# A transformer block on eight cores: early table load, GpSimd's weight splits later and in pieces, routing weights spread straight from SBUF, one multiplication by the gate

**Profiler page.** One profiled execution on the slowest core, in us unless ns is written; L12 is line 12 of the kernel. 1 busy time (PEld: TensorE's weight loads), 2 busy tenths in 40 slices (PEclk: granted clock), 3 DMA queues, 4 the chain that ended last, 5 costly groups with the idle time before them and its releaser, 6 DMA issues.

```text
span 118.2 us, 2099 instructions; the slowest of 8 cores (114.7 to 118.2 us)
## 1 busy us (share of the span) xinstructions
PE 96.8 (82%) x459; PEld 76.8 (65%) x459; DVE 84.5 (72%) x218; ACT 67.4 (57%) x138; POOL 49.9 (42%) x48
## 2 busy tenths in 40 slices
PE   0006893889999999959899998999997999999680
PEld 0006772257669789939688885778885888888470
DVE  0257779942475289775409999999837999989992
ACT  0334653183338949343179967392959898989000
POOL 5200589759999999000000075000003627096600
PEclk9999999999999999995557999999999999999999
DMA  1999930550434450000000000001894000000002
GB/s 27 208 261 314 329 139 3 175 177 3 144 93 143 161 177 0 8 0 0 0 0 0 0 0 3 8 0 40 188 310 178 0 0 6 0 0 6 0 0 89
DMA packets 4076, 9.42 MB, mean 80 GB/s; under 512 B 600, under 2 KB 1112, under 8 KB 4064
## 3 DMA queue, kind: packets, MB, share of 16 engines
q1 hardware_dynamic: 3472, 8.41, 23.2%
q0 software_dynamic: 160, 0.52, 1.5%
q10 hardware_dynamic: 432, 0.36, 1.3%
HBM read 9.01 MB, written 0.28 MB: 79 GB/s over the span
## 4 chain that ended last, share of the span: by engine, by line
PE 56%; DVE 16%; issue 11%; DMA 7%; ACT 5%; SPq 1%; DVEq 1%; ACTq 0%
PE bank L383 14%; PE bank L385 12%; PE bank L384 12%; PE bank L469 8%; DMA xn<-keys 7%; PE bank L378 5%; DVE ln_work L792 4%; DVE a_lo L921 4%; PE bank L485 2%; ACT probs L679 2%; PE bank L506 2%; DVE xn L936 1%; DVE pick L881 1%; SPq L279 1%; ACT xn L615 1%
## 5 line engine op out<-in xcount | busy, mean ns | idle before, releaser
L921 DVE TENSOR_TENSOR a_lo<-probs,a_hi 128x512 fp32r<-128x512 f32 x36 | 28.4, 818 | 0.3
L679 ACT ACTIVATE probs<-bank,cols_sb 128x512 f32<-128x512 f32 x36 | 24.1, 689 | 7.3 <-PE bank L385 4.8
L362 POOL TENSOR_TENSOR xn<-xn 128x512 f32<-128x512 f32 x6 | 10.9, 1824 | 26.1 <-DVE xn L936 25.8
L345 POOL TENSOR_TENSOR w_lo<-raw,w_hi 128x1024 fp32r<-128x1024 f32 x9 | 21.3, 2364 | 1.3
L343 POOL CAST w_hi<-raw 128x1024 fp32r<-128x1024 f32 x9 | 9.6, 1070 | 21.6 <-PE bank L385 21.5
L383 PE MATMUL bank<-a_hi,w_hi 128*128 128x512 f32 (+1 forms) x40 | 15.3, 382 | 2.5 <-DVE a_lo L921 1.6
L383 PE MATMUL bank<-h_hi,w_hi 128*128 128x512 f32 (+1 forms) x40 | 16.7, 417 | 0.3 <-ACT probs L679 0.3
L384 PE MATMUL bank<-h_lo,w_hi 128*128 128x512 f32 (+1 forms) x40 | 16.2, 404 | 0.0
L385 PE MATMUL bank<-h_hi,w_lo 128*128 128x512 f32 (+1 forms) x40 | 16.2, 404 | 0.0
L913 DVE CAST a_hi<-probs 128x512 fp32r<-128x512 f32 x18 | 11.2, 625 | 6.6 <-ACT probs L679 6.6
L384 PE MATMUL bank<-a_lo,w_hi 128*128 128x512 f32 (+1 forms) x40 | 14.8, 370 | 0.0
(11 more groups left out here) (119 smaller groups left out, 159.2 us busy)
## 6 DMA issues: line engine op xcount, KB each, us to landing
raw<-experts SPq DMA_DIRECT2D x9, 512.0 KB, 3.9
probsT<-route_scratch SPq DMA_DIRECT2D x8, 256.0 KB, 7.4
xn<-keys SPq DMA_DIRECT2D x4, 256.0 KB, 6.4
wmod_sb<-wmod POOLq DMA_DIRECT2D x1, 256.0 KB, 8.0
x_own<-own SPq DMA_DIRECT2D x1, 256.0 KB, 9.6
mask_sb<-mask POOLq DMA_DIRECT2D x1, 256.0 KB, 8.7
out<-xT SPq DMA_DIRECT2D x2, 128.0 KB, 1.8
wqkv_sb<-wqkv ACTq DMA_DIRECT2D x1, 192.0 KB, 7.3
```

Source lines behind the costliest of these rows:

```text
L345: nc.gpsimd.tensor_tensor(w_lo[:, s % SPLIT, :], raw[:, s % RAW, :], w_hi[:, s % SPLIT, :].bitcast(F32), ALU.subtract).then_inc(w_ready, 1)
L362: nc.gpsimd.tensor_tensor(acc[:, :], acc[:, :], yw[:, u % 2, :], ALU.add).then_inc(acc_ready, 1)
L679: nc.scalar.activation(a_sb[:, u % 2, at], bank[UP_BANK[f]][:, :], ACT.Gelu, bias=cols_sb[:, COL_BU + u * FC + f:COL_BU + u * FC + f + 1]) ...
L921: nc.vector.tensor_tensor(a_lo[:, u % 2, at], a_sb[:, u % 2, at], a_hi[:, u % 2, at].bitcast(F32), ALU.subtract).then_inc(a_lo_done, 1)
```

**Old kernel.**

- time, median of 3 runs: 119.71 us (119.02 to 120.38)
- span of the profiled execution (slowest core): 118.2 us
- spans of the cores: 114.7 to 118.2 us
- TensorE busy: 96.8 us (82%)
- VectorE busy: 84.5 us (72%)
- ScalarE busy: 67.4 us (57%)
- GpSimd busy: 49.9 us (42%)
- chain that ended last: PE 56%, DVE 16%, issue 11%, DMA 7%, ACT 5%

**Task.**

```python
mod = (silu(c) @ wmod).reshape(2, 6, 1, 128)      # sa, ca, ga, sb, cb, gb
ga, gb = clamp_magnitude(ga, 0.25), clamp_magnitude(gb, 0.25)
h = layernorm(x) * (1 + ca) + sa
x = x + ga * causal_attention(h, Wk, Wq, Wv)
h = layernorm(x) * (1 + cb) + sb
scores = sigmoid(h @ gate_w.T + gate_bias)
w = two best scores of each row, over their sum, zero elsewhere       # (T, 8)
y[e] = gelu(h @ Wu[e].T + bu[e]) @ Wd[e].T + bd[e]                   # e = 0..7, F = 512
shared = (gelu(h @ sWu.T + sbu) @ sWd.T + sbd) * 0.1
x = x + gb * (sum_e w[:, e] * y[e] + shared)
```

**Modification.** Five things change. ScalarE runs one small exponential before its first real one, so its table is loaded while the inputs arrive. GpSimd begins to split expert weights only when all key groups are normalised, and does each expert in four pieces of 256 columns, with a wait after each instruction. For the one-tile norms three operations take a column as a pointer scalar (tensor_scalar) in place of a second input tensor. The routing weights are spread over the partitions by eight DMAs that read one row of the SBUF tile each; the DRAM scratch is gone. The gate `gb` no longer multiplies the spread weights (ScalarE) and the shared output; VectorE multiplies by it in the last steps, where it also adds the residual, which GpSimd added before.

```diff
--- before.py
+++ after.py
@@ -87,7 +87,6 @@
 
 
 ROUTE_STEPS = (1, 2, 1, 0, 0, 0, 0, 0, 0)
-GATED = ((), (), (), (), (0, 1), (2, 3), (4, 5), (6, 7), ())
 WEIGHED = ((), (), (0,), (), (), (1, 2), (3, 4), (5,), (6,))
 
 
@@ -128,8 +127,8 @@
     MOD_PART = (slice(0, 2), slice(2, 6))
     RAW = 3
     SPLIT = 8
-
-    w_dram = nc.dram_tensor("route_scratch", (E, OWN), F32, kind="Internal").ap()
+    PARTS = 4
+    PART = 2 * F // PARTS
 
     with ExitStack() as ctx:
         def sb(name, shape, dt=F32):
@@ -143,13 +142,13 @@
         ident = sb("ident", [P, P])
         ident_r = sb("ident_r", [P, P], F32R)
         eps = sb("eps", [P, 1])
+        table_sink = sb("table_sink", [P, 1])
         mask_sb = sb("mask_sb", [P, GROUP])
         mask_r = sb("mask_r", [P, GROUP], F32R)
         cols_sb = sb("cols_sb", [P, NCOLS])
         down_count = sb("down_count", [P, E])
         silu = sb("silu", [P, 4])
         mods = sb("mods", [P, 6])
-        shared_gate = sb("shared_gate", [P, 1])
         mods_given = sb("mods_given", [P, 4])
         gate_sign = sb("gate_sign", [P, 2])
         q_scale = sb("q_scale", [P, 2])
@@ -218,7 +217,7 @@
         own_in, mask_in, cols_in, wqkv_in = sem("own_in"), sem("mask_in"), sem("cols_in"), sem("wqkv_in")
         wmod_in = [sem("wmod_in0"), sem("wmod_in1")]
         raw_in = [sem(f"raw_in{n}") for n in range(RAW)]
-        ident_ready, mask_ready, pool_step = sem("ident_ready"), sem("mask_ready"), sem("pool_step")
+        eps_ready, ident_ready, mask_ready, pool_step = sem("eps_ready"), sem("ident_ready"), sem("mask_ready"), sem("pool_step")
         dve_step, act_step, route_step = sem("dve_step"), sem("act_step"), sem("route_step")
         mods_given_ready, gates_ready = sem("mods_given_ready"), sem("gates_ready")
         silu_exp, silu_ready, mods_mm, mods_ready = sem("silu_exp"), sem("silu_ready"), sem("mods_mm"), sem("mods_ready")
@@ -238,9 +237,8 @@
         h2_done, h2_hi_done, h2_lo_done = sem("h2_done"), sem("h2_hi_done"), sem("h2_lo_done")
         gate_mm, logits_ready, sigmoid_exp = sem("gate_mm"), sem("logits_ready"), sem("sigmoid_exp")
         weight_ready, weightT_mm, weightT_ready = sem("weight_ready"), sem("weightT_mm"), sem("weightT_ready")
-        weight_out, x1T_mm, x1T_ready = sem("weight_out"), sem("x1T_mm"), sem("x1T_ready")
+        x1T_mm, x1T_ready = sem("x1T_mm"), sem("x1T_ready")
         w_bc_in = [sem(f"w_bc_in{e}") for e in range(E)]
-        gated_ready = sem("gated_ready")
         w_hi_done, w_ready = sem("w_hi_done"), sem("w_ready")
         up_done, gelu_done, a_hi_act, a_hi_dve, a_lo_done = (
             sem("up_done"), sem("gelu_done"), sem("a_hi_act"), sem("a_hi_dve"), sem("a_lo_done"))
@@ -272,7 +270,7 @@
         def _(sync):
             def load_expert(s):
                 if s >= RAW:
-                    sync.wait_ge(w_ready, s - RAW + 1)
+                    sync.wait_ge(w_ready, PARTS * (s - RAW + 1))
                 sync.dma_start(raw[:, s % RAW, :], experts[:, s, :]).then_inc(raw_in[s % RAW], 16)
 
             for g in range(GROUPS):
@@ -283,10 +281,8 @@
 
 
             sync.wait_ge(weightT_ready, 1)
-            sync.dma_start(w_dram, weightT[:, :]).then_inc(weight_out, 16)
-            sync.wait_ge(weight_out, 16)
             for e in range(E):
-                sync.dma_start(w_bc[:, e, :], w_dram[e:e + 1, :].broadcast_to([P, OWN])).then_inc(w_bc_in[e], 16)
+                sync.dma_start(w_bc[:, e, :], weightT[e:e + 1, :].unsqueeze(1).broadcast_to([1, P, OWN])).then_inc(w_bc_in[e], 16)
 
             for h in range(HALVES):
                 at = slice(h * HALF, (h + 1) * HALF)
@@ -303,7 +299,7 @@
                 instruction.then_inc(pool_step, 1)
                 pool.wait_ge(pool_step, own_step.next())
 
-            nc.gpsimd.memset(eps[:, :], LN_EPS)
+            nc.gpsimd.memset(eps[:, :], LN_EPS).then_inc(eps_ready, 1)
             chained(nc.gpsimd.memset(ident[:, :], 0.0))
             nc.gpsimd.affine_select(out=ident[:, :], in_=ident[:, :], compare_op=ALU.not_equal, fill=1.0, base=0,
                                     pattern=[[-1, P]], channel_multiplier=1).then_inc(ident_ready, 1)
@@ -331,8 +327,7 @@
                 chained(nc.gpsimd.tensor_tensor(clamped, clamped, gate_sign[:, :], ALU.mult))
                 nc.gpsimd.tensor_copy(ga_wide[:, :], mod(GA).broadcast_to([P, P])).then_inc(wide_ready, 1)
                 nc.gpsimd.tensor_copy(mod(SB), mods_given[:, SB - 2:SB - 1])
-                nc.gpsimd.tensor_scalar(mod(CB), mods_given[:, CB - 2:CB - 1], 1.0, None, ALU.add)
-                nc.gpsimd.tensor_scalar(shared_gate[:, :], mod(GB), 0.1, None, ALU.mult).then_inc(gates_ready, 1)
+                nc.gpsimd.tensor_scalar(mod(CB), mods_given[:, CB - 2:CB - 1], 1.0, None, ALU.add).then_inc(gates_ready, 1)
 
             gates()
 
@@ -340,11 +335,15 @@
                 pool.wait_ge(raw_in[s % RAW], 16 * (s // RAW + 1))
                 if s >= SPLIT:
                     pool.wait_ge(down_done, s - SPLIT + 1)
-                nc.gpsimd.tensor_copy(w_hi[:, s % SPLIT, :], raw[:, s % RAW, :]).then_inc(w_hi_done, 1)
-                pool.wait_ge(w_hi_done, s + 1)
-                nc.gpsimd.tensor_tensor(w_lo[:, s % SPLIT, :], raw[:, s % RAW, :], w_hi[:, s % SPLIT, :].bitcast(F32),
-                                        ALU.subtract).then_inc(w_ready, 1)
-
+                for part in range(PARTS):
+                    at = slice(part * PART, (part + 1) * PART)
+                    nc.gpsimd.tensor_copy(w_hi[:, s % SPLIT, at], raw[:, s % RAW, at]).then_inc(w_hi_done, 1)
+                    pool.wait_ge(w_hi_done, PARTS * s + part + 1)
+                    nc.gpsimd.tensor_tensor(w_lo[:, s % SPLIT, at], raw[:, s % RAW, at],
+                                            w_hi[:, s % SPLIT, at].bitcast(F32), ALU.subtract).then_inc(w_ready, 1)
+                    pool.wait_ge(w_ready, PARTS * s + part + 1)
+
+            pool.wait_ge(xn_dve, GROUPS)
             for s in range(2):
                 split_expert(s)
 
@@ -366,9 +365,6 @@
                 if SPLIT + u - 1 < SLOTS:
                     split_expert(SPLIT + u - 1)
                 add(u)
-            pool.wait_ge(acc_ready, SLOTS - 2)
-            pool.wait_ge(x1T_ready, 1)
-            nc.gpsimd.tensor_tensor(acc[:, :], acc[:, :], x1T[:, :], ALU.add).then_inc(acc_ready, 1)
 
 
         @block.tensor
@@ -507,7 +503,7 @@
                                  start=True, stop=True).then_inc(gate_mm, 1)
 
             def up(u, at=slice(0, OWN)):
-                pe.wait_ge(w_ready, u + 1)
+                pe.wait_ge(w_ready, PARTS * (u + 1))
                 if u == 0:
                     if at.start == 0:
                         pe.wait_ge(exp_done, CHUNK[TILES])
@@ -598,6 +594,8 @@
             act.dma_start(cols_sb[:, :], cols).then_inc(cols_in, 16)
             act.dma_start(wmod_sb[:, wmod_cols(0, 2)], wmod[:, wmod_cols(0, 2)]).then_inc(wmod_in[0], 16)
             act.dma_start(wqkv_sb[:, :], wqkv).then_inc(wqkv_in, 16)
+            act.wait_ge(eps_ready, 1)
+            nc.scalar.activation(table_sink[:, :], eps[:, :], ACT.Exp)
 
             def inverse_root(norm):
 
@@ -696,11 +694,6 @@
                 if u == 5:
                     act.wait_ge(x1T_mm, 1)
                     nc.scalar.copy(x1T[:, :], x1T_ps[:, :]).then_inc(x1T_ready, 1)
-                for e in GATED[u]:
-
-                    act.wait_ge(w_bc_in[e], 16)
-                    nc.scalar.activation(w_bc[:, e, :], w_bc[:, e, :], ACT.Identity,
-                                         scale=mod(GB)).then_inc(gated_ready, 1)
 
 
         @block.vector
@@ -781,6 +774,17 @@
                 guess, work, rstd = (ln_work[:, norm, n, 0:tiles] for n in (GUESS, WORK, RSTD))
                 if step == 1:
                     dve.wait_ge(guess_ready, norm + 1)
+                if tiles == 1:
+                    variance = moments[:, norm, 0:1, 1]
+                    if step == 1:
+                        done = nc.vector.tensor_scalar(work, guess, guess, -0.5, ALU.mult, ALU.mult)
+                    elif step == 2:
+                        wait_own("newton", norm, 1)
+                        done = nc.vector.tensor_scalar(work, variance, LN_EPS, work, ALU.add, ALU.mult)
+                    else:
+                        wait_own("newton", norm, 2)
+                        done = nc.vector.tensor_scalar(rstd, work, 1.5, guess, ALU.add, ALU.mult)
+                elif step == 1:
                     done = nc.vector.scalar_tensor_tensor(out=work, in0=guess, scalar=-0.5, in1=guess,
                                                           op0=ALU.mult, op1=ALU.mult)
                 elif step == 2:
@@ -926,10 +930,9 @@
                 bias = cols_sb[:, COL_BD + u:COL_BD + u + 1]
                 if u == 0:
                     dve.wait_ge(down_done, 1)
-                    nc.vector.tensor_scalar(acc[:, :], src[:, :], bias, shared_gate[:, :], ALU.add,
```

(16 more changed lines are left out.)

**Forecast.** Bounds: the keys' norms up to 24 us, then TensorE nearly always busy from 24 to 43 and from 62 us, VectorE as full in the expert stage. 4.2 + 1.2 - 0.7 + 1.1 + 0.5 = 6.3 us, 5.7 trusted: 114.0 us (110.8 to 118.3).

**Outcome.** Slower: a run takes 34.4% more time than it did.

The change made the kernel a third slower: 160.45 us (160.18 to 161.50) against 119.41 us of the kernel before measured beside it, a ratio of 1.344 (95% interval 1.335 to 1.354). The forecast was 114.0 us, 110.8 to 118.3.

The account below looks back on a forecast made before the run.

Parts of the forecast that it names:

- the cost of the spreading itself: Routing weights' eight spreading DMAs, 2.1 MB: taken as 8 us, with no term in the sum.
- the strongest way to the slower side: Spreading DMAs run no faster than 34 and 21 GB/s, taking some 76 us; end near 155 us; slower by over 1%: 0.20.
- the 47 GB/s that the change needed: Spreading DMAs: each expert has 5.6 us, so any rate above 47 GB/s is enough.
- a gain of 5.7 us: Whole kernel: the part trusted of the summed 6.3 us, giving 114.0 us.
- The norms of the keys: Start: two VectorE operations of 2.19 and 2.28 us beside GpSimd's subtraction lose their delay, saving 4.2 us on the path.
- The second norms: At 45.02 us, a 2.14 us VectorE operation: GpSimd still works there in 0.6 us pieces, so 1.2 us gained.
- What later pieces take back: Second norms and first expert: GpSimd's pieces now reach into them, giving 0.7 us back.
- the ninth expert's split: Beside it a low part took 2.87 instead of 0.69 us; four pieces save half that loss, 1.1 us.
- At the end: GpSimd's residual addition goes, 0.9 us; VectorE's added 0.7 us pass is half hidden by the last products: net 0.5 us.
- The early table load: Start, ScalarE: off the path, since the keys' arrival sets the time there; no gain counted.
- ScalarE's eight multiplications by the gate: Off the path, since TensorE sets the time there; no gain counted for removing them.

**Why the prediction was wrong.**

**The main cause.** Spreading the routing weights straight from SBUF made the kernel slower, 160.45 us where 114.0 was forecast; the rest of the change, taken together, made it faster. Each of the eight transfers of 256 KB reads one partition 128 times, and so runs at 27 GB/s: the trace shows about 27 GB/s from 80 to 155 us, and VectorE waits 46.2 us in eight waits for the weights. With only this path put back through DRAM the kernel took 114.54 us in place of 160.45; with only this path changed in the old kernel it took 172.33 us. The time follows from the rate: 2.1 MB at 27 GB/s are 78 us, begun at 78 us, so the last row lands at 156 us, and 4.2 us of weighing and storing follow.

**What limits the rate.** It is where the source lies in SBUF, neither the destination, the packets nor the path from SBUF to SBUF. With the same bytes and packets read from 16 partitions, eight times each, the rate was 97 GB/s (114.76 us), and from all 128, once each, it was 380 GB/s (114.45 us); both kernels weigh the experts by wrong numbers, since what they spread is not the routing weights. Fewer repeats go with more partitions in these two. But in the old kernel with the direct spreading every row is read 128 times, and the rate jumps at one passage from row to row alone, from the fourth row to the fifth, to 53 and 115 GB/s in two slices of 0.5 us: partitions 0 to 3 share a limit, and partition 4 lies outside it; which others go together these runs don't show. By the Trainium skill, page SBUF — State Buffer, section Door 1: The DMA port swizzle, partitions 0 to 3 share one port, and each port carries 27.2 GB/s: by that rule the trace agrees, as one row moved at 27 GB/s and only the fifth row ran beside the one ahead of it. For partitions 0 to 15 that rule gives four ports, 109 GB/s, where 97 were measured.

**The step that failed** was the cost of the spreading itself: the sum of the forecast has no term for it, as it took the transfers out of SBUF to be no slower than those out of DRAM, some 8 us for all eight. They took 78 us, and the missing term measured 160.45 - 114.54 = 45.9 us. The prediction did name this slowdown, as the strongest way to the slower side, with 155 us. But it put the case aside because the only transfer out of that tile, 34 and 21 GB/s over two slices, was just 16 KB, gave it 0.20, and left it out of the range. Those slices were the only measurement of this source in the trace. Both stood below the 47 GB/s that the change needed, and nothing in the trace showed the tile giving more. So this case should have been the forecast or at least had an even chance.

That the case put aside came near in its number, 155 us against 160.45, is in part luck. It named the source's one partition but took its rate from a transfer that read eight rows once each, in 0.6 us; no row before the change showed what an SBUF row read 128 times gives.

**The rest of the forecast, a gain of 5.7 us, was 1.4 us too high:** with the path put back the kernel gains 4.3 us (0.965 of the time before, 0.961 to 0.968). Its terms, by medians of the cores:

- The norms of the keys were to gain 4.2 us by GpSimd's later start: they end 4.8 us earlier (24.6 to 19.8 us). Right; the two VectorE steps of 2.2 us are back at 0.16.
- The second norms were to gain 1.2 us: the expert stage starts 6.0 us earlier, so 1.2 us more than the first norms gave. Right. With the splits whole and only later, the stage starts 2.6 us earlier; the pieces give the other 3.4 us.
- What later pieces take back was put at 0.7 us, beside 1.1 us saved at the ninth expert's split. This is the term with the wrong sign. The first slots (the shared expert and the first experts, from the first matmul of the expert stage to the copy of the routing weights out of PSUM) take 27.6 us in place of 23.1: 4.5 us lost where 0.4 us of gain stood. Thirty-six pairs of 0.40 and 0.73 us with waits between come to 1.4 us a pair, 5.6 us an expert where a whole pair took 3.5, so GpSimd works until 75 to 76 us. VectorE pays: its 51 operations in these slots took 25.5 us in sum in place of 21.1, which is 4.4 of the 4.5 us. With whole splits these slots take 24.0 us; but that run's start was later, and it was 1.5 us slower in all.
- Between the routing weights and the first weighing of an expert 1.5 us came back that I had not counted: 9.1 us in place of 10.6. Whole splits gave 10.5 there, with ScalarE's multiplications gone too, so it goes with the pieces and not with ScalarE. It is a part of the 4.5 us in which VectorE was late but TensorE was not: when the copy of the routing weights begins, TensorE has begun 93 of the experts' 240 matmuls, and 86 in the kernel before. So the first slots really lost 3.0 us.
- At the end, 0.5 us was forecast: 0.9 from GpSimd's addition of the residual, which goes, less 0.4 for a VectorE pass. The last three low parts of the activations, which VectorE makes beside that addition, took 2.96 us before, on five of the eight cores, and take 1.88 on all now, 1.1 us less. That is most of what the stretch from the first weighing to the last matmul gains, 1.5 us (25.3 to 23.8; as the median of each core's own stretch 1.1 us, and the same with whole splits). Behind the last matmul the kernel gives 0.8 back (4.2 us to the end of the span in place of 3.4), where VectorE's added pass of 0.74 us stands.

The early table load was forecast to be worth nothing, as the keys' arrival sets the statistics; it wasn't tried alone, and up to 0.6 us of the start's 4.8 us may be its own. ScalarE's eight multiplications by the gate were forecast to be off the path. With the rows coming late they were not: left between ScalarE's gelus they made the kernel end 14.0 us after the last row landed, where the changed kernel has 4.2.

**What to carry to other kernels.**

Price a transfer by the partitions on its source side as well as on its destination side: a row that sat in one SBUF partition left it at 27 GB/s with all DMA engines busy, while the same row in DRAM was read 128 times at up to 370 GB/s. When one term of a forecast rests on a rate, set the rate needed beside the one measured, and if the measured one is lower, make that the likeliest case. Splitting GpSimd's work into pieces shortens each wait of VectorE but adds overhead to each piece. Here it paid in the second norms with their short VectorE steps (3.4 us), and cost in the first expert slots, where VectorE is full (27.6 us in place of 24.0). Pieces until the second norms are done and whole splits after them, no run tried.

**What the hardware showed.**

- The rate out of SBUF grew with the number of partitions in the source: 27 GB/s for 1, 97 for 16, 380 for 128, the last steadier than out of DRAM, where slices ran from 102 to 372.
- Single rows read in turn out of partitions 0 to 7 kept to 27 GB/s, but for one jump, to 115 GB/s in a slice of 0.5 us, as partition 3 gave way to partition 4.
- A DMA issue waits when those ahead are slow: SyncE's issues of the one-row transfers took up to 9.7 us each, and 56.3 us for the eight, against 0.34 to 0.97 us out of DRAM.
- GpSimd's cast of 256 columns took 0.40 us against 1.07 for 1024, its subtraction 0.73 against 2.36: four pieces cost 4.5 us where the whole takes 3.4, before any wait between them.
- A one-column operation of VectorE with pointer scalars took 0.21 us against 0.16 with a second input tensor, and stayed at 0.21 us beside GpSimd where the other took up to 2.2 us. It isn't the form alone: the normalising step of the same norms, also with pointer scalars but 128 columns wide, took 0.35 us undisturbed, 0.52 as the median beside the pieces and up to 2.37 with whole splits.
